# Attention's scores with dense queries as the stationary operand, stacked in two layouts, in a kernel of cross-attention and experts

## The chip, the cores and the metric

The kernel runs on one core of a Trainium2 chip. The metric is the device time of one execution in microseconds. Three runs of the kernel before took 798.74, 805.40 and 806.39 us; the median is 805.4 us. One more execution was profiled, and every row below is from it.

## What is computed

64 sequences of 128 tokens, 128 wide, attend to 64 contexts of 120 tokens each, in 16 heads of 8; then every token goes to 2 of 8 experts. All of it is in float32:

```python
x = x + xattn(layernorm(x), ctx, ctx, wq, bq, wk, bk, wv, bv, wo, bo)
#   scores = (qh . kh) / sqrt(8); probs = softmax(scores); concat(probs @ vh) @ wo.T + bo
x = x + ffn(layernorm(x), gate_w, expert_bias, w1, w2, w3)
#   scores = softmax(x @ gate_w.T); the 2 best of scores + expert_bias
#   each chosen expert: (silu(t @ w1[e]) * (t @ w3[e])) @ w2[e], t the token times its score; summed per token
```

## The kernel before

**Units of work.** A *half* is eight heads of one sequence (`g`, 128 of them), a *pair* is two sequences or four halves (`p`, 32), a *quad* is four sequences (`n`, 16). Attention runs as a software pipeline over quads, written out by hand on each engine: a loop over `n` calls steps with shifted numbers, as in `at(scores, 8 * n + 6, HALVES)`, which does nothing outside the range. An engine runs its list in order, and a step that waits holds up everything behind it on that engine.

**The way of a pair.** TensorE transposes the normed tokens and the context (`turn_inputs`) and projects queries and keys (`project`), one head's element to a partition. ScalarE and VectorE split each into a high and a low part (`high_q`, `low_q`, `high_k`, `low_k`, into `qk`), so that three products of parts give the float32 result. Since a head has only 8 elements, the three parts of several heads are stacked along the partitions: SyncE writes `qk` to DRAM (`write_rows`, into `head_rows`) and reads it back with six DMAs into `qs` (`stack_q`, L243) and three into `ks` (`stack_k`, L252). In that stack the queries are spread: the partitions of heads of one parity hold zeros for the other (`clear_queries`), while the keys are dense, so that a product of 64 partitions separates the two heads of a group by which copy of the queries it takes. The buffers of `qs` and `ks` are three deep.

**Two products of scores.** `scores(g)` (L1151) puts queries on partitions, eight products of 63 x 128 stationary queries with 120 keys, in two row tiles of 64 partitions. It is used for the maxima alone: VectorE reduces them (`maxima`, L577). Ahead of the eight products stands one product of ones that only keeps TensorE busy (`keep_clock_up`, L1109). The maxima are transposed on TensorE (`turn_maxima`), copied by ScalarE (`shifts`), written to DRAM by SyncE (`write_maxima`, L257) and read back as the 64th row of each stack of queries (`stack_maxima`, L263). `turned_scores(g)` (L1173) then puts keys on partitions: four products of 64 x 120 stationary keys with 256 queries, with the maximum subtracted by that row, since the keys hold a row of ones there. ScalarE takes the exponentials (`exps`, L970), and `mix` (L1191) multiplies them with the values.

**The rest of a quad.** `turn_back`, `denominators`, `divide`, `turn_heads`, `out_proj`, `residual` finish attention; a second norm, `turn_normed`, `logits` and a chain of small VectorE steps choose the experts. `ranks` (L1229, L1232) counts with ten small products which row of its expert's list each token takes. GpSimd scales the rows (`gated_rows`) and scatters them to DRAM (`send`).

**SyncE's queue.** SyncE issues every DMA of attention in the order written: `write_rows`, the loads of x and of the context, `write_maxima`, `stack_k`, `stack_maxima`, `stack_q`, and one piece of expert weights a quad. In the profile, SPq rows are such issues: the time an issue holds SyncE, not the transfer. After attention it writes padding rows and the table of tiles and loads the experts' tokens.

**The experts.** 142 tiles of 128 tokens go through `up`, `gated`, `turn_hidden`, `down`, and GpSimd scatters the results; the change leaves these steps as they are, but for the buffers that their tokens and results share with the stacks.

Of the kernel before, what the change touches and what calls it, by code (L numbers as in the profile page):

```python
# [6 lines left out]
F32 = mybir.dt.float32  # L7
# [24 lines left out]
def build(nc, x, ctx_in, wqT, bq, wkT, bk, wvT, bv, woT, bo, gateT, ebias, w1, w2, w3, out):  # L32
# [26 lines left out]
    qk_dram = nc.dram_tensor("head_rows", [2, P, 4 * P + 4 * K], F32, kind="Internal").ap()  # L59
# [6 lines left out]
    with ExitStack() as stack:  # L66
# [11 lines left out]
        wq_s, wk_s, wv_s, wo_s = (sb(n, [P, D]) for n in ("wq_s", "wk_s", "wv_s", "wo_s"))  # L78
        gate_s = sb("gate_s", [P, E])
        bq_s, bk_s, bqs_s = sb("bq_s", [P, 1]), sb("bk_s", [P, 1]), sb("bqs_s", [P, 1])  # L80
# [15 lines left out]

        x_s, c_s = sb("x_s", [P, 3, 2 * D]), sb("c_s", [P, 3, 2 * D])
# [7 lines left out]
        qk = sb("qk", [P, 2, 4 * P + 4 * K], F32R)  # L105
        QH, QL, KH, KL = slice(0, 2 * P), slice(2 * P, 4 * P), slice(4 * P, 4 * P + 2 * K), slice(4 * P + 2 * K, 4 * P + 4 * K)
        qs, ks = sb("qs", [P, 3, 4, 2, 2, P], F32R), sb("ks", [P, 3, 4, 2 * K], F32R)
# [5 lines left out]
        xn2, xn2T = sb("xn2", [P, 2, 4, D]), sb("xn2T", [P, 4 * P])  # L113
        lmax, ex, esum, rsum = sb("lmax", [P, 4]), sb("ex", [P, 4, E]), sb("esum", [P, 4]), sb("rsum", [P, 4])
        prb, biased = sb("prb", [P, 4, E]), sb("biased", [P, 4, E])
        top, topi = sb("top", [P, 4, 8]), sb("topi", [P, 4, 8], U32)
        chosen = sb("chosen", [P, 2, 5, 2, E], BF16)
# [3 lines left out]
        rows = sb("rows", [P, 2, 2, ROW])  # L121
# [15 lines left out]
        old_q = qs[:, :, :, :, :, :].rearrange("p r s e b q -> p r (s e b q)").bitcast(F32)  # L137
        xs = old_q[:, 2, 0:NX * ROW].rearrange("p (q r) -> p q r", q=NX)
# [11 lines left out]
        both = old_q[:, 0:2, :].rearrange("p r n -> p (r n)").rearrange("p (y g k d) -> p y g k d", y=YB, g=LG, k=2)  # L150
# [7 lines left out]
        def xT_b(t):  # L158
# [5 lines left out]
        ready, bo_p, bo_ready = (sem(n) for n in ("ready", "bo_p", "bo_ready"))  # L164
# [5 lines left out]
                     "lmax lsub ex esum rsum prb biased top topi chosen gate_w gates pos row_of place_w places "  # L170
# [3 lines left out]
        qk_out, nm_out, nm_in = sem("qk_out"), sem("nm_out"), sem("nm_in")  # L174
        stacked_q, stacked_k = sem("stacked_q"), sem("stacked_k")
# [11 lines left out]
        N_WEIGHTS, N_LATE, N_CONSTS, N_READY = 7, 5, 18, 3  # L187
        PIECES = 2 * E
        STACK_Q, STACK_K = 16 * 6, 16 * 3
# [11 lines left out]
        def three_passes(eng, out, lhs, rhs, **where):  # L201


            (lh, ll), (rh, rl) = lhs, rhs
            eng.matmul(out, lh, rh, start=True, stop=False, **where)  # L205
            eng.matmul(out, lh, rl, start=False, stop=False, **where)  # L206
            return eng.matmul(out, ll, rh, start=False, stop=True, **where)  # L207

# [6 lines left out]
        def _(eng):  # L215
# [12 lines left out]
            def write_rows(p):  # L228
                eng.wait_ge(c.ql, p + 1)
                eng.wait_ge(c.kl, p + 1)  # L230
                if due(p - 1):
                    eng.wait_ge(stacked_q, STACK_Q * (p - 1))
                    eng.wait_ge(stacked_k, STACK_K * (p - 1))
# [12 lines left out]
            def stack_k(p):  # L246
# [1154 lines left out]
```

## Time and profile before

| what | value |
|---|---|
| median of three runs | 805.4 us |
| profiled execution | 798.06 us |
| its span, first to last instruction | 796.3 us |
| mean granted TensorE clock | 0.953 |
| first attention rows written to DRAM | 24.1 us |
| last maxima read back | 440.5 us |
| first load of experts' tokens | 459.9 us |
| DMA | 96.85 MB, 103,795 packets |

The span is cut in the rows below into the start, attention, a short passage and the experts. Busy times are of one core. An engine's busy time leaves out its DMA issues and semaphore instructions, so SyncE has no busy time at all on the page; what it does is read from the lengths of its issues and from what it waited for.

### The profile page before, as it was taken

The page shows a single profiled execution, that of the slowest core. Times are in us where ns is not written, and L with a number is a line of the kernel's source. Part 1 is how long each engine was busy: PE and PEld are TensorE (multiplying, and loading weights), DVE is VectorE, ACT ScalarE, POOL GpSimd, SP SyncE. Part 2 cuts the span into 40 slices and gives each one's busy share as a digit, 9 for nine tenths or more (in the row PEclk, how much of TensorE's full clock was granted, in tenths as well). Part 3 has the DMA queues.
Part 4 walks back from the last instruction along what each step waited for, and adds up shares of the span by engine and source line. Part 5 has one row for each costly group of instructions (what it writes and reads, how often), then busy time and mean ns, then how long its engine had stood idle before and what let it go on. Part 6 is the DMA issues. An engine that isn't in the chain of part 4 may idle for free.

```text
span 796.3 us, 23781 instructions
## 1 busy us (share of the span) xinstructions
PE 719.1 (90%) x7089; PEld 587.9 (74%) x7089; DVE 496.0 (62%) x1435; ACT 422.9 (53%) x960; POOL 421.5 (53%) x654
## 2 busy tenths in 40 slices
PE   0679999999899999999999769999999999999991
PEld 0356666676677777676666459999999899999991
DVE  3354757777577777667567435656655555568863
ACT  1225667777577777677575535454444344444440
POOL 5401222667567666666636535766766444444541
PEclk9976999999899999999899879999999999999996
DMA  2444444565566656666453121222222232157724
GB/s 56 136 119 121 121 146 144 151 184 153 154 173 182 169 144 161 167 159 161 115 148 80 50 54 52 82 68 72 75 74 69 71 92 67 49 161 234 218 74 159
DMA packets 103795, 96.85 MB, mean 122 GB/s; under 512 B 16174, under 2 KB 93362, under 8 KB 103608
## 3 DMA queue, kind: packets, MB, share of 16 engines
q1 hardware_dynamic: 86584, 74.26, 35.5%
q0 software_dynamic: 8640, 16.87, 6.3%
q10 hardware_dynamic: 8448, 4.20, 1.8%
q8 instruction: 63, 1.03, 0.5%
q14 instruction: 60, 0.49, 0.2%
HBM read 55.46 MB, written 40.72 MB: 121 GB/s over the span
## 4 chain that ended last, share of the span: by engine, by line
PE 69%; DMA 11%; SPq 7%; issue 4%; DVE 4%; ACT 2%; POOL 1%; POOLq 0%; DVEq 0%; ACTq 0%
PE u_b L1346 12%; PE score_b L1151 7%; PE u_b L1191 6%; PE m_a L1336 5%; PE turned_b L1173 4%; PE score_b L1109 4%; DMA head_rows<-qk 3%; PE score_b L205 3%; PE turned_b L207 3%; PE score_b L207 3%; PE turned_b L206 3%; PE turned_b L205 3%; PE score_b L206 3%; DVE nm L577 2%; PE m_a L1135 2%
## 5 line engine op out<-in xcount | busy, mean ns | idle before, releaser
L508 POOL DMA_INDIRECT expert_results<-v,qs x142 | 143.2, 1008 | 132.1 <-ACT v L1055 104.7
L577 DVE TENSOR_REDUCE nm<-score_b 128x8 f32<-128x960 f32 x128 | 148.2, 1158 | 98.7 <-PE score_b L1151 95.2
L477 POOL DMA_INDIRECT expert_rows<-rows,places x128 | 128.0, 1000 | 69.2 <-POOL rows L467 45.3
L970 ACT ACTIVATE pT<-turned_b 120x1024 f32<-120x1024 f32 x128 | 130.8, 1022 | 60.0 <-PE turned_b L1173 42.3
L813 DVE TENSOR_TENSOR v<-turned_b,v 128x352 f32<-128x352 f32 x142 | 74.4, 524 | 109.8 <-ACT v L1050 109.7
L1050 ACT ACTIVATE v<-score_b 128x352 f32<-128x352 f32 x142 | 65.9, 464 | 141.5 <-PE turned_b L207 141.5
L1346 PE MATMUL u_b<-w_s,v 128*128 (+1 forms) x852 | 121.0, 278 | 2.8 <-DVE v L819 1.8
L1346 PEld LDWEIGHTS u_b<-w_s,v 128*128 128x128 f32 (+1 forms) x852 | 106.0, 191 | 11.0 <-issue 7.3
L1151 PEld LDWEIGHTS score_b<-ks,qs 63*128 63x128 f32 x1024 | 70.3, 196 | 38.3 <-issue 38.3
L1151 PE MATMUL score_b<-ks,qs 63*128 63x120 f32 x1024 | 88.4, 294 | 0.0
L1191 PE MATMUL u_b<-pT,v 120*32 120x128 f32 x2048 | 86.3, 288 | 0.3 <-ACT pT L970 0.2
L819 DVE COPY v<-m_a 128x384 f32<-128x384 f32 x142 | 78.1, 550 | 5.6 <-PE m_a L1336 4.7
L1173 PE MATMUL turned_b<-qs,ks 64*120 64x256 f32 x512 | 64.0, 330 | 11.6 <-DMA qs<-maxima 9.3
L440 POOL TENSOR_SCALAR ve<-mv 128x2 f32<-128x2 f32 (+1 forms) x48 | 11.1, 232 | 117.6 <-DVE mv L556 83.7
L1336 PE MATMUL m_a<-ident,v 128*128 128x128 f32 (+1 forms) x426 | 70.0, 272 | 0.0
L1109 PE MATMUL score_b<-ones 128*128 128x512 bf16 x143 | 56.5, 415 | 8.3 <-DVE nm L577 8.1
L1191 PEld LDWEIGHTS u_b<-pT,v 120*32 120x32 f32 x2048 | 50.1, 112 | 18.2 <-issue 6.5
L205 PE MATMUL score_b<-w_h,qk 128*128 x142 | 58.2, 410 | 0.9 <-DVE qk L826 0.9
L1173 PEld LDWEIGHTS turned_b<-qs,ks 64*120 64x120 f32 x512 | 39.2, 191 | 25.5 <-DMA qs<-maxima 11.2
L1055 ACT ACTIVATE v<-u_b 128x128 f32<-128x128 f32 x142 | 39.5, 278 | 32.8 <-PE u_b L1346 13.7
L465 POOL TENSOR_TENSOR rows<-xn,gates 128x256 f32<-128x256 f32 x64 | 40.0, 625 | 23.0 <-DVE gates L680 15.4
L1336 PEld LDWEIGHTS m_a<-ident,v 128*128 128x128 f32 (+1 forms) x426 | 49.3, 136 | 0.0
(142 smaller groups left out, 1407.1 us busy)
## 6 DMA issues: line engine op xcount, KB each, us to landing
head_rows<-qk SPq DMA_DIRECT2D x32, 496.0 KB
qs<-head_rows SPq DMA_DIRECT2D x192, 64.0 KB
ks<-head_rows SPq DMA_DIRECT2D x96, 120.0 KB
qs<-expert_rows SPq DMA_DIRECT2D x142, 64.5 KB, 1.9
qs<-expert_results SPq DMA_DIRECT2D x16, 512.0 KB, 4.2
x_s<-in_x SPq DMA_DIRECT2D x32, 128.0 KB
out<-x ACTq DMA_DIRECT2D x16, 256.0 KB, 2.6
c_s<-in_ctx_in SPq DMA_DIRECT2D x32, 120.0 KB
```

The lines of the kernel that those rows point to most:

```text
L205: eng.matmul(out, lh, rh, start=True, stop=False, **where)
L477: eng.indirect_dma_start(xs_dram[n >= EARLY], bass.IndirectOffsetOnAxis(ap=places[:, n % 2, u, k:k + 1], axis=0), rows[:, h, k, :], None). ...
L508: eng.indirect_dma_start(y_dram[i], bass.IndirectOffsetOnAxis(ap=where, axis=0), y_s[:, q, :], None, bounds_check=2 * T_OF[i] - 1, oob_is_ ...
L577: eng.tensor_reduce(nm[:, p % 2, :].rearrange("p (a h n u) -> p a h n u", a=2, h=2, u=2)[:, :, h, :, u], score_b[:, :, 0:4 * K].rearrange( ...
L819: eng.tensor_copy(hidT[:, h, :, :], hT_b[:, 0:HC * P].rearrange("p (c t) -> p c t", c=HC)).then_inc(f.hT_e, 1)
L970: eng.activation(pT[0:K, g % 2 * 1024:g % 2 * 1024 + 1024].rearrange("k (a t) -> k a t", a=2), turned_b[0:K, :, :], ACT.Exp).then_inc(c.ex ...
L1109: eng.matmul(into[:, :], ones[:, :], ones[:, 0:1].broadcast_to((P, 512)), start=True, stop=True)
L1151: ins = eng.matmul(score_b[:, a, n * K:n * K + K], qs[rows_a, p % 3, s, e, u, :], ks[rows_a, p % 3, s, u * K:u * K + K], start=True, stop= ...
L1173: ins = eng.matmul(turned_b[0:K, a, n * 2 * P:n * 2 * P + 2 * P], ks[rows_a, p % 3, s, u * K:u * K + K], qs[rows_a, p % 3, s, :, u, :], st ...
L1191: ins = eng.matmul(u_b[VW * n:VW * n + VW, col:col + P], v1[0:K, w:w + VW], pT[0:K, t:t + P], start=(e == 0), stop=(e == 1), tile_position ...
L1336: ins = eng.transpose(hT_b[0:CHUNK[k], k * P:k * P + P], hid[:, h, k * P:k * P + CHUNK[k]], ident[:, :])
L1346: ins = eng.matmul(y_b[:, 0:D], hidT[0:CHUNK[k], h, k, :], w2_s[0:CHUNK[k], k, bass.ds(e * D, D)], start=(k == 0), stop=(k == HC - 1))
```

## The change

Scores for the maxima now take a dense stack of queries (`qd`) as the stationary operand and a spread stack of keys (`k2`), with the keys of two heads side by side, so that a product has 240 columns and a half has four products. The turned scores keep their form, with dense keys (`kd`) and spread queries (`q2`). So both queries and keys are stacked twice. Each stack is two buffers deep. The columns of the projections are put in another order on the chip, so that four rows of `head_rows` that belong to one partition follow one another, and a stacking DMA moves rows of 4 KB; the keys are padded from 240 to 256 columns. The biases, in the same order, are turned by two small products at the start. `ranks` multiplies the sum of a token's two choices (`picked`), five products in place of ten. The rows that GpSimd scatters have four buffers, not two, and are made one sequence ahead. Every engine's list has a new order; scores now run eight halves ahead of the turned scores, where it was six. Semaphores of overlapping DMAs are split in two by the pair's parity.

```diff
-    qk_dram = nc.dram_tensor("head_rows", [2, P, 4 * P + 4 * K], F32, kind="Internal").ap()
+    qk_dram = nc.dram_tensor("head_rows", [3, 4, P, 2 * P], F32, kind="Internal").ap()
...
-        qs, ks = sb("qs", [P, 3, 4, 2, 2, P], F32R), sb("ks", [P, 3, 4, 2 * K], F32R)
+        qd, k2 = sb("qd", [P, 2, 4, 2, P], F32R), sb("k2", [P, 2, 2, 4, W], F32R)
+        q2, kd = sb("q2", [P, 2, 2, 4, 2, P], F32R), sb("kd", [P, 2, 4, W], F32R)
...
-        rows = sb("rows", [P, 2, 2, ROW])
+        rows = sb("rows", [P, 4, 2, ROW])
...
             def write_rows(p):
...
-                eng.dma_start(qk_dram[p % 2], qk[:, p % 2, :].bitcast(F32)).then_inc(qk_out, 16)
-
-            def stack_q(p):
-                eng.wait_ge(qk_out, 16 * (p + 1))
-                if due(4 * p - 8): eng.wait_ge(c.ST, 4 * p - 8)
-                eng.wait_ge(cleared_q, min(p + 1, 3))
-                parts = qk_dram[p % 2].rearrange("(s x e) c -> e x s c", x=16, e=2)
-                for t, cols in enumerate((QH, QL, QH)):
+                eng.dma_start(qk_dram[p % 3].rearrange("t p c -> p t c"),
+                              qk[:, p % 2, :].rearrange("p (t c) -> p t c", t=4).bitcast(F32)).then_inc(qk_out[p % 2], 16)
+
+            def stack_scores(p):
+                eng.wait_ge(qk_out[p % 2], 16 * nth(p))
+                if due(4 * p - 4): eng.wait_ge(c.S, 4 * p - 4)
+                eng.wait_ge(cleared_q, 2 * min(p + 1, 2))
+                for t, part in enumerate((0, 1, 0)):
+                    eng.dma_start(qd[t:P:4, p % 2, :, :, :].rearrange("p s b q -> p (s b q)").bitcast(F32),
+                                  qk_dram[p % 3, part].rearrange("(x s) c -> x (s c)", s=4)).then_inc(scores_in[p % 2], 16)
+                for t, part in enumerate((2, 2, 3)):
                     for e in range(2):
-                        eng.dma_start(qs[4 * e + t:P:8, p % 3, :, e, :, :].rearrange("p s b q -> p s (b q)").bitcast(F32),
-                                      parts[e, :, :, cols]).then_inc(stacked_q, 16)
-
-            def stack_k(p):
...
-                for t, cols in enumerate((KH, KH, KL)):
-                    eng.dma_start(ks[t:P:4, p % 3, :, :].bitcast(F32), parts[:, :, cols]).then_inc(stacked_k, 16)
+                        eng.dma_start(k2[4 * e + t:P:8, p % 2, e, :, :].rearrange("p s c -> p (s c)").bitcast(F32),
+                                      qk_dram[p % 3, part].rearrange("(x e s) c -> e x (s c)", e=2, s=4)[e]
+                                      ).then_inc(scores_in[p % 2], 16)
+
+            def stack_turned(p):
+                eng.wait_ge(qk_out[p % 2], 16 * nth(p))
+                if due(4 * p - 4): eng.wait_ge(c.ST, 4 * p - 4)
+                eng.wait_ge(cleared_q, 2 * min(p + 1, 2))
+                for t, part in enumerate((2, 2, 3)):
+                    eng.dma_start(kd[t:P:4, p % 2, :, :].rearrange("p s c -> p (s c)").bitcast(F32),
+                                  qk_dram[p % 3, part].rearrange("(x s) c -> x (s c)", s=4)).then_inc(turned_in[p % 2], 16)
+                for t, part in enumerate((0, 1, 0)):
+                    for e in range(2):
+                        eng.dma_start(q2[4 * e + t:P:8, p % 2, e, :, :, :].rearrange("p s b q -> p (s b q)").bitcast(F32),
+                                      qk_dram[p % 3, part].rearrange("(x e s) c -> e x (s c)", e=2, s=4)[e]
+                                      ).then_inc(turned_in[p % 2], 16)
...
             for n in range(-6, QUADS + 6):
-                at(write_rows, 2 * n + 6, PAIRS)
...
+                at(write_maxima, 2 * n - 3, PAIRS)
+                at(stack_scores, 2 * n - 1, PAIRS)
+                at(stack_maxima, 2 * n - 3, PAIRS)
+                at(load_c, 2 * n + 1, PAIRS, 1)
+                at(write_rows, 2 * n, PAIRS)
+                at(load_piece, n - 2, QUADS)
+                at(load_x, 2 * n + 4, PAIRS, 1)
+                at(stack_turned, 2 * n - 2, PAIRS)
+                at(write_maxima, 2 * n - 2, PAIRS)
+                at(stack_scores, 2 * n, PAIRS)
+                at(stack_maxima, 2 * n - 2, PAIRS)
+                at(write_rows, 2 * n + 1, PAIRS)
+                at(load_c, 2 * n + 2, PAIRS, 1)
+                at(stack_turned, 2 * n - 1, PAIRS)
+                at(load_x, 2 * n + 5, PAIRS, 1)
                 later(n)
...
             def scores(g):
...
-                for n in range(4):
-                    s, e = 2 * h + n // 2, n % 2
+                for n in range(2):
+                    s = 2 * h + n
                     for a in range(2):
                         rows_a = slice(64 * a, 64 * a + 63)
-                        ins = eng.matmul(score_b[:, a, n * K:n * K + K], qs[rows_a, p % 3, s, e, u, :],
-                                         ks[rows_a, p % 3, s, u * K:u * K + K],
+                        ins = eng.matmul(score_b[:, a, n * 2 * K:n * 2 * K + 2 * K], qd[rows_a, p % 2, s, u, :],
+                                         k2[rows_a, p % 2, :, s, u * K:u * K + K],
                                          start=True, stop=True, tile_position=(64 * a, 0))
...
             def turned_scores(g):
...
                 if g % 4 == 0:
-                    eng.wait_ge(nm_in, 16 * (p + 1))
+                    eng.wait_ge(turned_in[p % 2], STACK * nth(p))
+                    eng.wait_ge(nm_in[p % 2], 16 * nth(p))
...
-                eng.wait_ge(c.chosen, n + 1)
+                eng.wait_ge(c.picked, n + 1)
...
-                for k in range(2):
-                    eng.matmul(m_b[:, 4 * E:9 * E], before[:, :], picked[:, :, k, :], start=(k == 0), stop=False)
+                eng.matmul(m_b[:, 4 * E:9 * E], before[:, :], picked[:, n % 2, :, :], start=True, stop=False)
                 for b in range(4):
-                    for k in range(2):
-                        ins = eng.matmul(m_b[:, (5 + b) * E:9 * E], ones[:, :],
-                                         picked[:, b:b + 1, k, :].broadcast_to((P, 4 - b, E)),
-                                         start=False, stop=(b == 3 and k == 1))
+                    ins = eng.matmul(m_b[:, (5 + b) * E:9 * E], ones[:, :],
+                                     picked[:, n % 2, b:b + 1, :].broadcast_to((P, 4 - b, E)),
+                                     start=False, stop=(b == 3))
...
-            for n in range(-6, QUADS):
-                at(scores, 8 * n + 6, HALVES)
-                at(turned_scores, 8 * n, HALVES)
...
+            for n in range(-6, QUADS + 6):
                 at(turned_scores, 8 * n + 1, HALVES)
                 at(mix, 8 * n, HALVES)
+                at(scores, 8 * n + 9, HALVES)
...
```

## Rows read from the trace of the kernel before

**Rows 1.** The page's first part: busy time, share of the span and instructions.
```profile
PE 719.1 (90%) x7089; PEld 587.9 (74%) x7089; DVE 496.0 (62%) x1435; ACT 422.9 (53%) x960; POOL 421.5 (53%) x654
```

**Rows 2.** Windows: span, length, engines' busy time (x instructions), clock, DMA share, GB/s.
```profile
24.00:80.00 56.00, 47.52 (x323) 30.17 (x323) 24.51 (x42) 20.39 (x41) 9.10 (x23) 0.79 0.46 132
120.00:400.00 280.00, 269.54 (x3311) 194.18 (x3309) 200.28 (x648) 196.63 (x365) 178.43 (x320) 0.97 0.60 158
462.00:796.00 334.00, 309.75 (x2340) 299.39 (x2340) 201.05 (x534) 140.46 (x444) 177.41 (x194) 0.97 0.35 99
...
720.00:760.00 40.00, 39.89 (x292) 37.19 (x290) 33.11 (x73) 16.57 (x55) 20.12 (x19) 1.00 0.75 223
```

**Rows 3.** Groups by line, TensorE, 120 to 400 us: count, busy, mean, idle.
```profile
L1109 PE MATMUL score_b<-ones 128*128 128x512 bf16 x89 | 34.5, 388 | 1.3 <-DVE nm L577 1.3
```

**Rows 4.** Waits, TensorE, 120 to 400 us: total, times, longest.
```profile
PE turned_b L1173 <- DMA qs<-maxima: 8.9, 9, 2.1
```

**Rows 5.** Waits, SyncE's queue, 120 to 400 us, all of them.
```profile
SPq L249 <- PE turned_b L1173: 32.2, 22, 2.3
SPq L257 <- ACT nm_s L965: 22.4, 18, 3.8
SPq L252 <- DMA head_rows<-qk: 7.1, 5, 2.2
SPq L263 <- DMA maxima<-nm_s: 1.2, 3, 0.7
```

**Rows 6.** DMA issues on SyncE by line: ns shortest/median/longest, first and last start.
```profile
L243 SPq DMA_DIRECT2D qs<-head_rows x192: 563/595/1653, 29.1 to 425.3; - x192
L252 SPq DMA_DIRECT2D ks<-head_rows x96: 597/612/1545, 27.0 to 420.8; - x96
L263 SPq DMA_DIRECT2D qs<-maxima x32: 492/514/538, 52.6 to 440.5; - x32
L366 SPq DMA_DIRECT2D qs<-expert_results x16: 331/431/1239, 699.8 to 785.4; - x16
L353 SPq DMA_DIRECT2D qs<-expert_rows x142: 288/338/917, 459.9 to 759.8; - x142
```

**Rows 7.** Timeline of SyncE's queue, one `stack_q`: start, duration.
```profile
268.77 3.77 SPq L243 DMA_DIRECT2D qs<-head_rows  x6
```

**Rows 8.** Groups by line, TensorE, whole span: the products that change and their neighbour.
```profile
L1151 PE MATMUL score_b<-ks,qs 63*128 63x120 f32 x1024 | 88.4, 294 | 0.0
...
L1173 PE MATMUL turned_b<-qs,ks 64*120 64x256 f32 x512 | 64.0, 330 | 11.6 <-DMA qs<-maxima 9.3 <-ACT pT L970 2.1
...
L1232 PE MATMUL m_b<-chosen,ones 128*128 128x32 bf16 (+3 forms) x128 | 5.5, 172 | 0.0
L1229 PE MATMUL m_b<-chosen,before 128*128 128x40 bf16 x32 | 3.5, 188 | 0.0
```

**Rows 9.** Groups by line and form, VectorE, 120 to 400 us: a small addition.
```profile
L647 DVE TENSOR_TENSOR biased<-prb,eb_b 128x32 f32<-128x32 f32 x11 | 1.9, 175 | 0.0
```

**Rows 10.** DMA, 120 to 400 us: packets and bytes.
```profile
DMA packets 44163, 44.35 MB, mean 158 GB/s; under 512 B 6328, under 2 KB 39908, under 8 KB 44068
```

**Rows 11.** Timeline, start: GpSimd's fill of the keys, TensorE's first product.
```profile
5.49 2.50 POOL L420 MEMSET ks<- 128x2880 f32 x1
...
12.00 0.77 PE L1102 MATMUL m_c<-wo_s,bv_s 128*128 128x128 f32 x2 [12.00 <-DMA eb_b<-in_ebias]
```

**Rows 12.** Waits, SyncE's queue, 24 to 441 us, the four of stacks and maxima.
```profile
SPq L257 <- ACT nm_s L965: 45.0, 28, 7.2
SPq L249 <- PE turned_b L1173: 44.4, 29, 3.0
SPq L252 <- DMA head_rows<-qk: 10.6, 7, 2.2
...
SPq L263 <- DMA maxima<-nm_s: 4.3, 5, 2.0
```

More of the change, by code:

```diff
@@ L207, in three_passes, with wait_rows_out @@
             return eng.matmul(out, ll, rh, start=False, stop=True, **where)
+        def wait_rows_out(eng):
+            for h in range(2):
+                eng.wait_ge(qk_out[h], 16 * PAIRS // 2)
         def settled(eng):
@@ new lines, in _ @@
+                at(ex_sum, n - 2, QUADS - 2)
+                at(stats2, 4 * n - 2, B - 4)
+                at(share, n - 2, QUADS - 2)
+                at(stats1, 4 * n + 14, B)
+                at(stats2, 4 * n - 1, B - 4)
+                at(probabilities, n - 2, QUADS - 2)
+                at(bias, n - 2, QUADS - 2)
+                at(var2, 4 * n - 3, B - 4)
+                at(maxima, 8 * n + 11, HALVES)
+                at(best, 4 * n - 8, B - 8)
+                at(best, 4 * n - 7, B - 8)
@@ new lines, in _ @@
+            for n in range(-6, QUADS + 6):
+                at(normalise2, 4 * n - 5, B - 8)
+                at(exps, 8 * n + 1, HALVES)
+                at(high_q, 2 * n + 4, PAIRS)
+                at(high_k, 2 * n + 4, PAIRS)
+                at(normed, n - 2, QUADS - 2)
+                at(heads, 2 * n - 1, PAIRS - 2)
+                at(exps, 8 * n + 2, HALVES)
+                at(router, n - 2, QUADS - 2)
+                at(normalise1, 4 * n + 10, B)
+                at(normalise1, 4 * n + 11, B)
+                at(exps, 8 * n + 3, HALVES)
+                at(context, 2 * n, PAIRS - 1)
+                at(values, 2 * n + 4, PAIRS)
+                at(exps, 8 * n + 4, HALVES)
+                at(high_part, n, QUADS)
+                at(shifts, 2 * n + 2, PAIRS)
+                at(inputs, 2 * n + 5, PAIRS)
+                at(exps, 8 * n + 5, HALVES)
+                at(high_k, 2 * n + 5, PAIRS)
+                at(high_q, 2 * n + 5, PAIRS)
+                at(exps, 8 * n + 6, HALVES)
+                at(normalise1, 4 * n + 12, B)
+                at(heads, 2 * n, PAIRS - 2)
+                at(normalise2, 4 * n - 4, B - 8)
+                at(exps, 8 * n + 7, HALVES)
+                at(normalise1, 4 * n + 13, B)
+                at(normalise2, 4 * n - 3, B - 8)
+                at(normalise2, 4 * n - 2, B - 8)
+                at(context, 2 * n + 1, PAIRS - 1)
+                at(values, 2 * n + 5, PAIRS)
+                at(exps, 8 * n + 8, HALVES)
+                at(shifts, 2 * n + 3, PAIRS)
+                at(inputs, 2 * n + 6, PAIRS)
@@ L1100, in _ @@
             eng.wait_ge(consts, N_CONSTS)
+            eng.wait_ge(ready, 4)
+            for i in range(2):
+                ins = eng.matmul(m_b[:, i:i + 1], b_turned[:, i, :], ident[0:1, 0:1], start=True, stop=True)
+            ins.then_inc(bias_p, 1)
             eng.wait_ge(late_weights, 16 * N_LATE)
@@ L1295, in _ @@
                 at(mix, 8 * n + 7, HALVES)
-                at(project, 2 * n + 5, PAIRS)
+                at(values, 2 * n + 5, PAIRS)
+                at(turned_scores, 8 * n + 8, HALVES)
+                at(scores, 8 * n + 16, HALVES)
+                at(turn_back, 2 * n + 1, PAIRS - 1)
+                at(turn_maxima, 2 * n + 3, PAIRS)
+                at(turn_inputs, 2 * n + 6, PAIRS)
             eng.wait_ge(table, 32)
```

395 lines of the change are left out of this document (162 added, 233 removed).

## The prediction

> **What bounds the kernel now.** I read the page first, for the engines' shares [rows 1]: TensorE is busy 90% of the span, the others 53 to 62%. The windows [rows 2] then split the span: attention from about 24 to 441 us, the experts from 462 on. The change touches only attention, so the experts' 334 us are left alone. In 120 to 400 us TensorE is busy 269.5 of 280 us and VectorE, ScalarE and GpSimd 200, 197 and 178 us, so attention looks bound by TensorE. The clock filler of `scores` runs once per half of a sequence and gives the pace [rows 3]: 89 halves in 280 us, 3.146 us each, 12.58 us for a pair (four halves). Little of that is idling; the wait that stands out is for the maxima's round trip through DRAM [rows 4], 8.9 us in 22.25 pairs, 0.40 us a pair.
>
> The engine that the page's busy shares leave out is SyncE, whose queue issues every DMA of attention in a written order. Its waits in the same 280 us [rows 5] add up to 62.9 us, 2.83 us a pair. So of 12.58 us SyncE spends 9.75 us issuing: it has 22% left. One issue is not short [rows 6]: a stacking DMA of queries takes 595 ns, one of keys 612 ns, and six in a row take 3.77 us [rows 7], so with (3.77 - 6 x 0.595) / 5 = 0.04 us between them; I take 0.045. A pair's nine stacking DMAs thus cost 6 x 0.595 + 3 x 0.612 + 9 x 0.045 = 5.81 us, and everything else on SyncE 9.75 - 5.81 = 3.94 us.
>
> **The change part by part.**
>
> *Scores.* Eight products of 120 columns in a half become four of 240. Now eight cost 88.4 / 128 = 0.691 us of busy time; the nearest row for the new ones are four products of 256 columns at 64.0 / 128 = 0.500 us [rows 8]. That takes 0.19 us off a half, 0.76 us off a pair. Bounds: nothing (if the columns alone counted, since 960 columns stay 960 per half) and 0.35 us a half (if the number of products alone counted). I take the row of the 256 columns, which has the same row tiling and half the stationary loads.
>
> *Ranks.* Ten products a quad become five: (3.5 + 5.5) / 16 = 0.56 us [rows 8], half of it gone, 0.14 us a pair. VectorE gains one addition per quad, nearest row 175 ns [rows 9], 0.09 us a pair beside 80 us of idle time in 280: nothing. If VectorE were the bound it would be 16 x 0.175 = 2.8 us.
>
> *Lead.* Scores run eight halves ahead of the turned scores rather than six, so the round trip of the maxima gets about 3 us more; I count its 0.40 us a pair as gone, if SyncE issues in time: in the new order nine issues of `stack_scores`, 5.0 us by the price below, stand between a pair's `write_maxima` and `stack_maxima`, where three did. TensorE alone could then go at 12.58 - 0.76 - 0.14 - 0.40 = 11.28 us a pair.
>
> *The two layouts.* This is the term that decides. Dense queries with spread keys (`stack_scores`: 3 + 6 DMAs) and dense keys with spread queries (`stack_turned`: 3 + 6): 18 stacking DMAs a pair in place of 9, all still on SyncE, in front of the maxima's and the loads' DMAs. What one costs depends on a form that the trace lacks: 16 or 32 partitions that step by 8 or 4, with one unbroken row of 4 KB on both sides. Rows near it [rows 6]: the old stacking at 595 ns (same steps, but four pieces a partition); the maxima's row into qs at 514 ns (steps of 64 partitions, one unbroken row each); the experts' results at 431 ns (4 KB rows, no step); the experts' tokens at 338 ns (short rows, no step). I take 514 ns: it alone has both the step and the unbroken row, though only two partitions. Ends 338 and 612 ns. Then SyncE needs 3.94 + 18 x (0.514 + 0.045) = 14.0 us a pair. That is over TensorE's 11.28, so SyncE sets the pace, 1.42 us slower than now. The row write into DRAM now goes in four pieces of 1 KB a partition; I leave it at its price, the issue being one as before. With two buffers rather than three, `stack_scores` waits for the scores two pairs back, and the maxima's and rows' DMAs queue behind it; while SyncE is late that wait is over before it is reached, and if TensorE sets the pace it leaves a pair's 11.3 us for 5 us of issues: nothing.
>
> The Trainium skill speaks the other way here: "DMA: Bandwidth & Descriptors", section "Issuing engines are not separate DMA queues", says that the sequencer's time for starting a DMA is usually small relative to the DMA itself. Taken so, the 18 issues would be hidden, and the time would be that of the first rival below; the trace here does not agree, with 595 ns of issue for 64 KB and 78% of a pair spent issuing.
>
> *Bytes.* A pair writes 512 rather than 496 KB of rows and stacks 1,536 rather than 744 KB. Over 22.25 pairs that is 18 MB on top of 44.35 MB [rows 10], 62 MB. At the present rate per busy time (0.60 of the engines for 158 GB/s [rows 2]) that would be a share of 0.84; at the rate of the stage that loads 4 KB rows (0.75 for 223 GB/s [rows 2]) it would be 0.75. Busier, not full.
>
> *Start, rows, end.* Four memsets of spread queries and keys replace three on VectorE in its idle start. GpSimd fills 4,096 columns rather than 2,880, 2.50 us now [rows 11]: about 1.1 us more, ending near 9.3 us, and TensorE starts at 12.0 us on a load [rows 11], so nothing; without that cover 1.1 us. Two bias loads in place of four come off SyncE's start and a small chain of products and copies comes on: nothing. Rows of the expert stage with four buffers free GpSimd, which isn't the bound: nothing. SyncE's last steps (padding rows, tile table) keep their place behind the last maxima; SyncE being late, they are late with it, which the sum by pairs holds.
>
> **Sum.** 31 pairs x 1.42 us = 44 us. Cross-check over the whole stretch: SyncE's main waits from 24 to 441 us are 104.3 us [rows 12], 62.9 of them in the middle [rows 5], so some 41 us lie in the two ends, where latency rules. In all SyncE is asked for 32 x (14.0 - 9.75) = 136 us more than now and has 104 us of waits to fill; 32 us over if it never waited, 32 + 20 = 52 us if half the ends' waits stay. Against the profiled execution (798.06 us, span 796.3) 44 us give 842 us; the median of the three runs, 805.4, lies 7 us higher, and I say **845 us**, between the two.
>
> **The rivals.**
>
> *Issuing is cheap enough (faster).* Place: SyncE's 18 stacking issues. Price: it decides below 362 ns, where 3.94 + 18 x (p + 0.045) falls under TensorE's 11.28 us. At 338 ns SyncE needs 10.8 us, TensorE sets the pace, and 31 x 1.30 = 40 us go: 758 us; 765 us against the median. For it: the rows at 338 ns, and old descriptors in four pieces that the new ones haven't. Against it: every row with stepped partitions takes 514 ns or more. The rule of the Trainium skill quoted above would give this case. Chance 0.24.
>
> *An issue costs what dense 4 KB rows cost (no change).* At 431 ns SyncE needs 3.94 + 18 x 0.476 = 12.5 us a pair, today's 12.58. TensorE's gain is then all spent waiting for stacks: 796 us, 803 against the median. For it: the same row length. Against: no step there. Chance 0.14.
>
> *It costs more than the issue (much slower).* Old price of 600 ns, 15.5 us a pair: 31 x 2.97 = 92 us, 890 us; with TensorE waiting in each pair, the granted clock would also fall below the 0.97 of 120 to 400 us (it was 0.79 in 24 to 80 us, where TensorE was busy 47.5 of 56 us [rows 2]). Chance 0.08 for 890 us or over.
>
> *The products don't get cheaper.* If four of 240 columns cost what eight of 120 do, TensorE stays at 12.0 us a pair. Under my forecast that changes nothing, as SyncE is slower; in the first rival it would leave 31 x 0.54 = 17 us of the gain. It is within that rival's chance.
>
> **How the numbers follow.** Forecast 0.54: SyncE's queue becomes the bound at 480 to 590 ns an issue, 13.4 to 15.4 us a pair, so 823 to 885 us, 820 to 888 with the runs' spread. The whole range, 765 to 890 us, reaches down to the first rival's time, leaving about a tenth out on either side. About 1% (8 us) is what can be told from no change. Slower by over that: 0.54 + 0.08 = 0.62. Within: the second rival but for its edges, 0.12. Faster: 0.24 and those edges, 0.26.
>
> **What would show it.** Right: SyncE's waits in the steady stretch nearly gone; stacking issues near 0.51 us, 18 a pair; the filler's pace near 3.5 us a half; TensorE idle before `scores` and `turned_scores`, released by the stacking DMAs; score products near 0.5 us a half. Wrong: stacking issues under 0.4 us, with SyncE still waiting for TensorE or the maxima; then the pace follows TensorE. An issue of 0.43 us with the pace unchanged is the second rival. DMA queues near full share with issues stretched to a microsecond would be a cause that I price at little.

## The result: 898 us, 12% slower

The changed kernel takes 898.15 us (median of ten runs, 896.33 to 907.65) against 801.41 us for the kernel before (ten runs beside them, 797.68 to 806.39): a ratio of 1.123, interval [1.118, 1.127]. The profiled execution took 898.21 us, 100 us more than that of before. The forecast was 845 us, with a range to 890: the direction and the place were right, the size was not. Every ratio is taken over fast executions alone (some run a per cent or two longer at a lower granted clock), so it can lie some tenths of a per cent from the ratio of the medians beside it.

**Where the time went.** The page's busy shares after the change:

```profile
PE 729.3 (81%) x6501; PEld 585.8 (65%) x6501; DVE 505.1 (56%) x1457; ACT 417.0 (47%) x960; POOL 425.0 (47%) x656
```

The windows of the changed kernel (span, length, engines' busy time, clock, DMA share, GB/s):

```profile
24.00:80.00 56.00, 37.99 (x211) 21.75 (x211) 22.34 (x40) 15.59 (x32) 9.24 (x23) 0.82 0.48 142
120.00:400.00 280.00, 222.19 (x2261) 155.01 (x2260) 162.24 (x511) 151.53 (x288) 138.56 (x247) 0.84 0.63 176
```

Against [rows 1, 2]: in 120 to 400 us every engine does less in the same time. TensorE falls from 269.5 to 222.2 us, and so do the three others. No engine became busier there, so what became the bound is not on this line of the page. The DMA engines went from a share of 0.60 to 0.63 only. The filler, which runs once a half and so gives the pace, ran 70 times in 280 us, where it ran 89 times [rows 3]: 4.0 us a half, 16.0 us a pair, where it was 12.58 us.

```profile
L1135 PE MATMUL score_b<-ones 128*128 128x512 bf16 x70 | 30.0, 428 | 0.0
```

31 pairs of 3.42 us more would be 106 us. From the first row write to the last maxima read back, attention took 416 us before (24.1 to 440.5) and 515 us now (26.9 to 541.5), 98 of the 100 us. The experts are untouched.

**Who waits now.** All waits of TensorE in 120 to 400 us (total us, times, longest), to be held against [rows 4]:

```profile
PE turned_b L1197 <- issue: 56.7, 16, 6.5
PE m_a L1143 <- DMA c_s<-in_ctx_in: 0.8, 1, 0.8
```

All waits of SyncE's queue in the same stretch, where [rows 5] had four:

```profile
SPq L272 <- DMA head_rows<-qk: 0.5, 1, 0.5
```

SyncE waited 62.9 us before and waits 0.5 us now: it issues without a pause. TensorE, once per pair, stands 3.5 us on average in front of the turned scores. The profile puts "issue" there because it finds no semaphore event to name; the order of time finds the cause. First the chain of waits of the changed kernel, on TensorE's side (start, duration, what):

```profile
315.68 0.63 PE m_a L1161 x4
316.30 5.87 issue
322.17 0.78 PE turned_b L1197 x4
```

Then the timeline of its SyncE queue for the same moment (start, duration, line):

```profile
308.65 4.28 SPq L276 DMA_DIRECT2D q<-head_rows  x6
313.03 0.52 SPq L283 DMA_DIRECT2D maxima<-nm_s  x1
313.66 1.74 SPq L259 DMA_DIRECT2D qd<-head_rows  x3
315.44 3.75 SPq L263 DMA_DIRECT2D k<-head_rows  x6
319.31 0.53 SPq L290 DMA_DIRECT2D q<-maxima  x1
```

TensorE stops at 316.30 us. The maxima that it needs left for DRAM in an issue that ended at 313.55, but the DMA that brings them back is issued at 319.31, behind nine stacking DMAs for scores two pairs further on (5.5 us); it is issued by 319.84, and the turned scores start at 322.17. The timeline of TensorE has 15 such stops in 120 to 400 us, and all are alike: the turned scores start 1.6 to 2.5 us after the issue for the maxima ended, while the last issue for `q2` lies 8.6 to 11.3 us back. So it is the maxima that come last, and not the stacks. It is the caveat of the part "Lead", come true each pair.

**What an issue takes.** SyncE's issues by line (shortest/median/longest ns, first and last start), against [rows 6]:

```profile
L259 SPq DMA_DIRECT2D qd<-head_rows x96: 467/587/1700, 30.1 to 517.8; - x96
L263 SPq DMA_DIRECT2D k<-head_rows x192: 577/589/1749, 31.9 to 522.0; - x192
L272 SPq DMA_DIRECT2D kd<-head_rows x96: 448/590/1158, 49.4 to 535.2; - x96
L276 SPq DMA_DIRECT2D q<-head_rows x192: 471/590/1792, 51.7 to 539.0; - x192
L283 SPq DMA_DIRECT2D maxima<-nm_s x32: 373/522/577, 56.2 to 539.7; - x32
```

Unbroken rows of 4 KB brought next to nothing: 0.59 us where the old stacking took 0.595 and 0.612. The means matter more than the medians, since some issues take over a microsecond: added up over the timeline of 120 to 400 us, the 316 stacking issues take 207.7 us with the pauses inside each group, 0.657 us apiece and 11.9 us a pair; the 202 of before took 135.0 us, 0.668 apiece and 6.07 us a pair. The rest of SyncE's list is 16.0 - 11.9 = 4.1 us a pair, against 12.58 - 2.83 - 6.07 = 3.7.

### The profile page after: what moved, and what is told of

Read it like the earlier page. It is cut to its first block, busy times and chain, and to the rows that moved or that the text cites. A ratio compares the mean times of both kernels' runs of the same rounds, so it can differ in the third digit from the quotient of the medians.

```text
span 896.5 us, 22928 instructions
## 1 busy us (share of the span) xinstructions
PE 729.3 (81%) x6501; PEld 585.8 (65%) x6501; DVE 505.1 (56%) x1457; ACT 417.0 (47%) x960; POOL 425.0 (47%) x656
## 4 chain that ended last, share of the span: by engine, by line
PE 47%; SPq 32%; issue 9%; DMA 5%; DVE 2%; POOL 2%; ACT 2%; POOLq 0%; DVEq 0%; ACTq 0%
PE u_b L1367 10%; SPq L276 9%; SPq L263 8%; PE m_a L1357 5%; SPq L272 4%; SPq L259 4%; PE u_b L1215 3%; PE score_b L217 2%; PE turned_b L1197 2%; PE turned_b L219 2%; PE score_b L218 2%; PE turned_b L218 2%; PE score_b L219 2%; PE turned_b L217 2%; PE score_b L1176 2%
## 5 line engine op out<-in xcount | busy, mean ns | idle before, releaser
L537 POOL DMA_INDIRECT expert_results<-v,qd x142 | 142.9, 1006 | 132.3 <-ACT v L1079 103.3
L1197 PE MATMUL turned_b<-q,kd 64*120 64x256 f32 x512 | 72.4, 365 | 96.9 <-issue 92.2
L1197 PEld LDWEIGHTS turned_b<-q,kd 64*120 64x120 f32 x512 | 44.1, 211 | 119.7 <-issue 116.7
L1215 PE MATMUL u_b<-pT,v 120*32 120x128 f32 x2048 | 83.8, 289 | 1.1 <-ACT pT L994 1.1
L1176 PE MATMUL score_b<-k,qd 63*128 63x240 f32 x512 | 70.7, 358 | 0.0
L1176 PEld LDWEIGHTS score_b<-k,qd 63*128 63x128 f32 x512 | 43.7, 211 | 38.6 <-issue 38.6
L1135 PE MATMUL score_b<-ones 128*128 128x512 bf16 x143 | 60.9, 445 | 6.9 <-DVE nm L620 4.7
L491 POOL TENSOR_TENSOR rows<-xn,gates 128x256 f32<-128x256 f32 x64 | 42.2, 659 | 19.1 <-DVE gates L729 18.7
```

The lines of the kernel that those rows point to most:

```text
L537: eng.indirect_dma_start(y_dram[i], bass.IndirectOffsetOnAxis(ap=where, axis=0), y_s[:, q, :], None, bounds_check=2 * T_OF[i] - 1, oob_is_ ...
L1176: ins = eng.matmul(score_b[:, a, n * 2 * K:n * 2 * K + 2 * K], qd[rows_a, p % 2, s, u, :], k2[rows_a, p % 2, :, s, u * K:u * K + K], start ...
L1197: ins = eng.matmul(turned_b[0:K, a, n * 2 * P:n * 2 * P + 2 * P], kd[rows_a, p % 2, s, u * K:u * K + K], q2[rows_a, p % 2, :, s, u, :], st ...
L1215: ins = eng.matmul(u_b[VW * n:VW * n + VW, col:col + P], v1[0:K, w:w + VW], pT[0:K, t:t + P], start=(e == 0), stop=(e == 1), tile_position ...
```

## The experiments

Two theories stand at the start. **A**: SyncE's time to issue, count by price, sets the pace of attention. **B**: the doubled bytes do, or some other cost of the transfers, and SyncE's queue is only where it shows. From e3 on the question becomes what sets the pace once SyncE is relieved. Times are medians of four to ten executions, or of one where that is said. They stand beside those of the kernel before on the same chip, which took 796 to 804 us.

**e1, half the bytes in as many DMAs.**

```diff
-  eng.dma_start(qd[t:P:4, p % 2, :, :, :]...,   qk_dram[p % 3, part].rearrange("(x s) c -> x (s c)", s=4))
+  eng.dma_start(qd[t:P:4, p % 2, 0:2, :, :]..., qk_dram[p % 3, part].rearrange("(x s) c -> x (s c)", s=4)[:, 0:2 * W])
   (kd, k2 and q2 likewise)
```

> The changed kernel with the same 18 stacking DMAs a pair, each moving half a row (2 KB rather than 4 KB): two of a partition's four groups of heads are left out of the stacks. Theory A (SyncE's queue is the bound by the number of its issues times their price): issues stay at 0.59 us, a pair at 15.6 us, the time at 890 to 900 us. Rival B (the transfers are the bound and hold the issues up): half the stacked bytes, issues well under 0.59 us, 850 us or less.

Measured: 895.0 us in one execution (before: 796.05). Its window of 120 to 400 us:

```profile
120.00:400.00 280.00, 218.13 (x2292) 152.86 (x2290) 166.03 (x523) 151.83 (x290) 138.12 (x246) 0.87 0.49 127
```

Its issues of the line of `k2` (shortest/median/longest ns):

```profile
L263 SPq DMA_DIRECT2D k<-head_rows x192: 577/590/1480, 32.0 to 521.0; - x192
```

The DMA engines drop from 0.63 to 0.49 of their time and from 176 to 127 GB/s; the issue (0.590 us at the median, 0.658 in the mean) and the pace (70 halves in 280 us) stay. Bytes are not the cause.

**e2, as many DMAs and bytes, on neighbouring partitions.**

```diff
-  eng.dma_start(k2[4 * e + t:P:8, p % 2, e, :, :]...
+  eng.dma_start(k2[64 * e + 16 * t:64 * e + 16 * t + 16, p % 2, e, :, :]...
   (qd, kd and q2 likewise, the third DMA of qd and of kd into k2 and q2)
```

> The changed kernel with the same number of stacking DMAs and bytes, but each lands on neighbouring partitions (16 or 32 in a row) in place of every 8th or 4th; the stacks then hold the rows in the wrong places, so only the time counts. If the step is what an issue costs: 0.43 to 0.47 us in place of 0.59, a pair 12.7 to 13.4 us, 810 to 830 us. If the few partitions or the pace of such issues in a row cost it: 0.59 us still, about 898 us.

Measured: 826.66 us in one execution, against 898. The same window of e2:

```profile
120.00:400.00 280.00, 249.75 (x2755) 173.70 (x2753) 195.97 (x635) 180.82 (x346) 170.50 (x301) 0.93 0.78 213
```

And its issues of the same line:

```profile
L263 SPq DMA_DIRECT2D k<-head_rows x192: 407/420/1645, 31.4 to 441.2; - x192
```

Without the step from partition to partition an issue takes 0.42 us, 0.17 us less, and the mean over all stacking issues is 0.489 in place of 0.657 us: 18 x 0.168 = 3.0 us a pair. The pace went from 16.0 to 13.3 us a pair (84 halves); the sum gives that when SyncE's waits, 5.7 us in 280 and so 0.3 a pair, are added. So the price of an issue does set the pace, and the step is 0.17 us of it. The DMA engines carried 213 GB/s here, where the changed kernel moves 176: a second answer to theory B.

**e3, one issue in three of the scores' stacks.** The maxima need not be exact, as they cancel in the softmax; with only the high parts stacked, `stack_scores` has three DMAs, not nine.

```diff
-  for t, part in enumerate((0, 1, 0)):   (qd)
+  for t, part in enumerate((0,)):
-  for t, part in enumerate((2, 2, 3)):   (k2)
+  for t, part in enumerate((2,)):
```

> The changed kernel with scores for the maxima from the high parts alone: stack_scores issues 3 DMAs in place of 9 (the other stacked rows stay zero); TensorE's products keep their number and size. A softmax may be shifted by any number near the maximum, so the output stands. Theory A: 6 x 0.632 = 3.8 us off SyncE's 15.6 us a pair, 11.8 us, still a little over TensorE's 11.3: 898 - 31 x 3.8 = 780 us, faster than the kernel before. Rival B (bytes, a quarter of the stacked ones gone): 840 us or more. If TensorE with its halved clock sets the pace: no faster than 860 us.

Measured: 794.19 us against 796.05, ratio 1.001 [0.996, 1.006]: level with before, and some 100 us under the changed kernel. Its window:

```profile
120.00:400.00 280.00, 258.27 (x2903) 180.04 (x2903) 207.70 (x661) 191.82 (x365) 185.64 (x325) 0.96 0.65 182
```

The longest of its SyncE's waits there:

```profile
SPq L290 <- DMA maxima<-nm_s: 5.8, 6, 1.6
```

TensorE's groups by line there, the scores' products and the filler (count, busy, mean, idle):

```profile
L1176 PE MATMUL score_b<-k,qd 63*128 63x240 f32 x356 | 44.7, 329 | 0.0
L1135 PE MATMUL score_b<-ones 128*128 128x512 bf16 x89 | 35.0, 393 | 0.0
```

Six issues a pair fewer took 3.4 us off a pair (16.0 to 12.58). That it did not come to the 780 us expected has its reason on SyncE: all its waits together are 9.8 of 280 us, 0.4 a pair, so with 12 stacking issues (8.0 us by their mean of 0.666) and 4.1 us of other things it is still nearly full. The gain on TensorE is there and is not collected: 44.7 / 89 = 0.50 us a half for the scores, 0.69 before.

**e6, the kernel before with its nine stacking DMAs issued twice**, the second time into buffers that nothing reads.

```diff
+  def nine_more(p):   # after stack_q(p), the same nine reads of head_rows into spare and spare_k
```

> The kernel before with each pair's nine stacking DMAs issued a second time, into buffers that nobody reads; nothing else is changed. Theory A: 9 x 0.645 = 5.8 us more on SyncE, 9.75 + 5.8 = 15.55 us a pair against today's 12.58: 801 + 31 x 2.97 = 893 us. If the changed kernel is slow by its order or its products and not by its issues: 801 to 815 us.

Measured: 961.52 us in one execution. The filler ran 63 times in 120 to 400 us, so a pair took 17.8 us:

```profile
L1126 PE MATMUL score_b<-ones 128*128 128x512 bf16 x63 | 29.7, 472 | 4.2 <-DVE nm L594 4.2
```

Nine idle DMAs a pair, with none of the other edits, slow the old kernel by 165 us. It is 68 us more than the count by price gives, so here something is added. SyncE's waits in 120 to 400 us:

```profile
SPq L255 <- DMA head_rows<-qk: 16.8, 12, 2.1
SPq L252 <- PE turned_b L1190: 9.5, 6, 2.5
SPq L272 <- ACT nm_s L982: 6.2, 5, 2.7
```

And the window of e6:

```profile
120.00:400.00 280.00, 243.40 (x2344) 172.32 (x2335) 138.83 (x443) 140.17 (x257) 117.76 (x217) 0.76 0.58 154
```

SyncE still waits 33.0 us in 280, 2.1 us a pair. The other 15.7 us it issues, as the 15.55 us of the count have it, and 31 pairs of 2.1 us of waits are 65 of the 68 us. Why SyncE waits is open: the old order was not made for a late SyncE, and the granted clock is 0.76; the two were not tried apart.

**e4 and e5, x and context loaded by ScalarE's queue; and then no filler.** Both on e3.

```diff
-  at(load_c, ..., PAIRS, 1)        at(load_x, ..., PAIRS, 1)           (SyncE's list)
+  at(load_x, 2 * n + 7, PAIRS, 3)  at(load_c, 2 * n + 8, PAIRS, 3) ... (ScalarE's list)
-  keep_clock_up(16 if g == 0 else 1, score_b[:, 0, :])                 (e5 only)
+  if g == 0: keep_clock_up(16, score_b[:, 0, :])
```

> e3 with the loads of x and of the context (after the first three pairs) issued from ScalarE's queue. Theory A (SyncE's queue still set e3's pace of 12.56 us a pair): 0.53 + 0.50 us of issues and some 0.2 us of gaps and semaphores leave it, 11.3 us a pair, where TensorE by its own work stands too: 794 - 31 x 1.25 = 755 us, faster than the kernel before. Rival: in e3 TensorE or the halved clock set the pace: 785 us or more.

> e4 without the product of ones ahead of each half's scores (the sixteen at the start stay). If e4 is bound by TensorE: 0.3 us less a half, 1.2 us a pair, up to 37 us less than e4, unless the granted clock falls. If e4 is bound by SyncE's queue: as e4 within 1%. If the clock needs the filler: slower than e4.

Measured: e4 800.94 us against 803.53, 1.001 [0.997, 1.006]; e5 786.24, 0.985 [0.976, 0.994]. The 755 us expected of e4 were a miss. SyncE was relieved, as it waited 36 us in 280, but a new wait took its place (e4, the longest wait of TensorE):

```profile
PE score_b L1192 <- DVE nm L620: 20.8, 10, 3.3
```

And VectorE's longest wait:

```profile
DVE st L592 <- DMA x_s<-in_x: 29.2, 11, 3.9
```

VectorE was late with the maxima because its statistics waited 29 us for x, whose load ScalarE issued only after a step of its own had waited. A transfer moved to another queue takes over that queue's waits. Without the filler (e5) TensorE could make up part of that: 15 us less than e4 on the same chip, the granted clock at 0.90 in place of 0.97 in 120 to 400 us.

**e7, the three keys' DMAs of the turned scores issued by ScalarE**, and **e9, e7 without the filler.** Both on e3; x and context stay on SyncE, which has nine stacking issues left.

```diff
-  for t, part in enumerate((2, 2, 3)): eng.dma_start(kd[t:P:4, ...   (SyncE, in stack_turned)
+  def stack_keys(p): ... the same three                              (ScalarE, twice a quad, ahead of exps)
```

> e3 with the three stacking DMAs of dense keys (kd) issued from ScalarE's queue, the loads still on SyncE's. Theory A: 3 x 0.632 = 1.9 us off SyncE's 12.56, 10.7 us a pair; ScalarE 8.6 + 1.9 = 10.5 us; TensorE's 11.3 us sets the pace: 755 us. If an issue in ScalarE's list delays the exponentials, more: 770 to 790 us. Rival (the pace isn't SyncE's): 785 us or more.

> e7_keys_on_act without the clock filler that stands ahead of each half's scores. Theory A (with nine issues a pair on SyncE, TensorE and ScalarE set the pace): the filler's 0.39 us a half comes off, 1.5 us a pair, down to SyncE's 5.0 + 9 x 0.632 = 10.7 us: about 745 to 760 us if TensorE's clock holds. Rival (the filler pays for itself by the clock): the granted clock falls from 1.00 in 120 to 400 us to 0.90 or below and the time is 780 to 800 us.

Measured: e7 791.43 us against 803.53, 0.990 [0.981, 0.998]; **e9 778.85 us against 801.70, 0.974 [0.967, 0.980]**, which beats both kernels, though with six of the 18 stacking DMAs left out as in e3. The window of e7:

```profile
120.00:400.00 280.00, 247.59 (x2998) 181.46 (x3046) 213.73 (x695) 196.27 (x381) 186.38 (x329) 1.00 0.69 188
```

The window of e9:

```profile
120.00:400.00 280.00, 243.99 (x3019) 181.41 (x3019) 216.01 (x695) 197.33 (x384) 195.65 (x341) 0.97 0.68 190
```

The two largest waits of TensorE and of SyncE in e9, 120 to 400 us:

```profile
PE turned_b L1203 <- ACT pT L991: 26.9, 22, 2.1
PE m_a L1149 <- DMA c_s<-in_ctx_in: 3.3, 4, 1.4
SPq L287 <- DMA maxima<-nm_s: 12.8, 10, 2.6
SPq L280 <- ACT nm_s L986: 9.9, 9, 2.1
```

Half of the filler's records (46 of 92) are missing from e7's trace, as they are in e4, e8 and e12, so TensorE is busier there than the windows say. e7's time lies in the range of its rival, 785 us or more: SyncE waits again (48 us in 280 in e7), so it is no longer the bound alone. In both runs TensorE's longest wait is for ScalarE's exponentials, which now stand behind ScalarE's own issues (617 ns each). e9 runs at 11.8 us a pair (95 halves), not the 10.7 that SyncE alone would allow. Its time lies between the two cases expected: the clock fell from 1.00 to 0.97 only, and the exponentials hold TensorE where SyncE no longer does.

**e10, the kernel before without the filler**, a control for e5 and e9; and **e11, the changed kernel without it.** The edit is that of e5.

> The kernel before without the clock filler, as a control for e5 and e9: if taking the filler away is a gain by itself, it shows here. TensorE loses 0.39 us a half of 3.146: 1.55 us a pair, bounded by SyncE's 9.75 us of issues; if the clock holds, 760 us. If the clock falls as it did in e5 (0.97 to 0.90 in 120 to 400 us), no change, 790 to 805 us; if it falls to half in stretches, slower, 820 us or more.

> The changed kernel without the clock filler. Theory A (SyncE sets the pace): TensorE is given 0.43 us a half that it does not need; 16.0 us a pair stays, so 895 to 905 us, with the granted clock in 120 to 400 us below its 0.84. Rival (TensorE's work is still on the path in each pair): 4 x 0.43 = 1.7 us a pair less, about 845 us.

Measured: e10 816.16 us against 801.70, 1.020 [1.014, 1.026]; e11 898.38 us, 1.120 [1.114, 1.127]. The window of e10:

```profile
120.00:400.00 280.00, 258.22 (x3049) 194.79 (x3042) 186.27 (x617) 186.34 (x344) 171.34 (x309) 0.87 0.59 152
```

TensorE's wait that grew in e10:

```profile
PE turned_b L1173 <- DMA qs<-maxima: 19.3, 12, 2.7
```

The window of e11:

```profile
120.00:400.00 280.00, 214.21 (x2245) 159.10 (x2243) 164.09 (x524) 153.34 (x292) 138.28 (x247) 0.80 0.65 176
```

TensorE's wait that stays in e11:

```profile
PE turned_b L1197 <- issue: 61.1, 17, 5.6
```

In e11 127 products of 0.43 us are taken off TensorE, 55 us, and the time does not move (898.38 against 898.15). This agrees with the bound but is a weaker test than the 55 us suggest: in 120 to 400 us the filler's 30.0 us go and the other products take 22.0 us more, at a granted clock of 0.80 in place of 0.84, so that TensorE is spared 8.0 us; its waits grow from 57.5 to 63.7 us. e10 shows that dropping the filler is no gain by itself. In the old kernel it costs 2%: the clock falls from 0.97 to 0.87, and the wait for the maxima doubles [rows 4]. So dropping the filler pays where the queue is relieved, and not in the old kernel. Why the clock holds in e9 is not shown. It is not for want of pauses: TensorE's waits in 120 to 400 us add up to 34.7 us in e9 and to 21.7 in e10, and yet the granted clock is 0.97 in e9 and 0.87 in e10.

**e8 and e12, the whole change on three queues.** All 18 DMAs of a pair with all their bytes, twelve issued by SyncE, three of `kd` by ScalarE and three of `q2` by GpSimd; e12 issues GpSimd's two pairs later in GpSimd's order.

```diff
-  for e in range(2): eng.dma_start(q2[4 * e + t:P:8, p % 2, e, ...   (SyncE)
+  for e in range(1): ...                                            (SyncE)
+  def stack_queries(p): ... e = 1                                   (GpSimd)
   e8:  at(stack_queries, 2 * n + 8, PAIRS)   at(stack_queries, 2 * n + 9, PAIRS)
   e12: at(stack_queries, 2 * n + 6, PAIRS)   at(stack_queries, 2 * n + 7, PAIRS)
```

> The whole changed kernel with all 18 stacking DMAs of a pair, the same bytes and steps, but three of kd's issued by ScalarE and three of q2's by GpSimd, so that SyncE issues 12. Theory A (SyncE's time to issue sets the pace, whatever the other queues move): SyncE needs as much as with 12 issues before, 4.6 + 12 x 0.632 = 12.2 us a pair or the 12.56 us measured, so about 790 to 800 us, 100 us under the changed kernel and level with the kernel before; its waits in 120 to 400 us stay small. Rival B (18 transfers of such rows are too much for the DMA engines, whoever issues them): 14 to 16 us a pair, 850 to 900 us.

> e8_three_queues with GpSimd's three DMAs of q2 for a pair issued two pairs later in GpSimd's own order. In e8 GpSimd stood 13.6 us a quad in front of them, since it reached them before the turned scores had freed the buffer, and held up the scale factors that ScalarE and SyncE then waited for. Theory A (the count on SyncE sets the pace; e8 lost its time to that wait alone): all 18 DMAs of a pair are issued and all bytes moved, 12 of them by SyncE, and the pace is that of 12 issues, 12.2 to 12.6 us a pair, 785 to 805 us. Rival B (18 such transfers a pair are too much for the DMA engines, whoever issues them): 14 to 16 us a pair, 850 to 900 us, with little waiting left on GpSimd. Rival C (GpSimd still late or early there): GpSimd's wait in front of its DMAs remains, and the time lies between.

Measured: e8 974.73 us, 1.218 [1.210, 1.226]; e12 883.00 us, 1.100 [1.095, 1.106]. Both miss. In e8 GpSimd came to its DMAs before the turned scores had freed the buffer, stood there 121.9 of 280 us, and ScalarE waited 65.9 us for the scale factors queued behind:

```profile
POOL q L522 <- issue: 121.9, 15, 13.8
ACT xn L1022 <- POOL sh L472: 65.9, 7, 10.4
```

In e12 that wait is gone (6.7 us). The window of e12:

```profile
120.00:400.00 280.00, 226.49 (x2335) 160.73 (x2367) 165.63 (x541) 156.36 (x297) 168.92 (x309) 0.84 0.65 183
```

Its SyncE's three largest waits:

```profile
SPq L281 <- ACT nm_s L999: 28.4, 9, 4.4
SPq L251 <- DMA q<-head_rows: 15.9, 9, 2.9
SPq L236 <- ACT xn L968: 13.9, 8, 2.6
```

And its TensorE's largest wait:

```profile
PE m_a L1162 <- DMA c_s<-in_ctx_in: 21.5, 9, 4.5
```

A pair takes 15.6 us (18 in 280), and the time lies in the range of rival B. But SyncE waits 64.0 us of that stretch, 3.6 a pair, so it issues for 12.0 us, as theory A has it for twelve. What speaks against B is that the DMA engines carry less than in e2 (183 against 213 GB/s), and that a transfer of `q2` from SyncE lands 2.6 us after its issue at the median, where it took 2.4 us in e3 and 3.3 us in e9, both much faster. What is left is waits across engines: SyncE's row write for reads of three pairs back that GpSimd issued, SyncE's maxima for ScalarE, TensorE for a context that SyncE loads late. SyncE is relieved, but its written order seems not to be made for it. Which of these waits begins the ring was not separated, so that the whole change would pay with its stacks on several queues is not shown.

## Why the prediction was wrong

**SyncE as the bound: right.** The change doubles the stacking DMAs on a queue with 22% left, and the queue fills: waits of 62.9 us fall to 0.5. e1 (nothing won by sparing bytes), e2 (2.7 us a pair by shorter issues) and e3 (3.4 us a pair by sparing six of them) show it from three sides, and e11 (nothing lost or won with TensorE at a lower clock and without the filler) agrees.

**The price of an issue: the step that failed.** "I take 514 ns: it alone has both the step and the unbroken row." Measured: 590 ns at the median and 0.657 us with pauses and long issues, where the sum had 0.559. Those 0.098 us, 18 times a pair, are 1.8 of the 2.0 us by which 16.0 exceeds the 14.0 us predicted; the other 0.2 is in the rest of the list (4.1 against 3.9 us), where for one the maxima's write rose from 339 to 522 ns at the median. Of the 1.8 us, 1.4 are the price at the median: with 590 ns the sum gives 15.4 us a pair and 885 us, still inside the range. The other 0.4 are issues of over a microsecond and pauses, which the sum had at 0.045 us each. I had the unbroken row down as what makes an issue cheaper, and it is worth nothing here: four pieces and one piece a partition cost the same. The partition step is the dear part, 0.17 us by e2, and of it the two-partition row at 514 ns was no fair sample. The nearest row was the old stacking itself, with the same step over as many partitions. By its mean, 0.668 us, and the 3.7 us of other work that goes with it, the same sum gives 18 x 0.668 + 3.7 = 15.7 us a pair, and 31 x 3.1 = 97 us: within 4 us of the measured 100. That is the third rival's working (600 ns, 15.5 us a pair), to which I gave a chance of 0.08.

**Medians in a sum.** Six in a row "take 3.77 us" [rows 7] was one clean group. The 202 stacking issues of that stretch took 135.0 us, 6.07 us a pair and not 5.81. A median leaves out the few issues of over 1 us, and a full queue has no slack in which to hide them.

**The rule of the Trainium skill.** That the time to start a DMA is usually small relative to the DMA ("DMA: Bandwidth & Descriptors", section "Issuing engines are not separate DMA queues") was set against this trace rightly. One issue is indeed shorter than its transfer (0.59 us against some 2.4 us to landing for `q2`), but 18 of them follow one another on one queue while their transfers overlap. The Trainium skill has the other case too: in "Perfetto Trace Analysis", section "What 'DMA-bound' means", a kernel can be bound on the sequencer of the engine that issues, with large descriptors as the remedy. The first half is this case. The remedy is not, as far as the runs go: the size of the rows, halved in e1, changed no issue.

**Products of scores: right.** 0.50 us a half was predicted, and e3 has 44.7 / 89 = 0.50 at a clock of 0.96. In the changed kernel the whole span has more, at the lower clock:

```profile
L1176 PE MATMUL score_b<-k,qd 63*128 63x240 f32 x512 | 70.7, 358 | 0.0
...
L1253 PE MATMUL m_b<-picked,ones 128*128 128x32 bf16 (+1 forms) x64 | 3.9, 172 | 0.0
L1251 PE MATMUL m_b<-picked,before 128*128 128x40 bf16 x16 | 3.0, 190 | 0.1
```

It is 70.7 / 128 = 0.55 us a half here, under 0.69 all the same [rows 8]. The ranks went from 9.0 to 6.9 us, 0.13 us a quad and 0.07 a pair, half of what I counted. Neither counts while SyncE is the bound.

**The maxima's round trip: wrong.** The longer lead was to remove 0.40 us a pair, "if SyncE issues in time". It doesn't, and the wait is 3.2 us a pair (56.7 / 17.5) in the place of 0.40. The sign that I gave, TensorE released by the stacking DMAs, was off as well: the maxima release it.

**Bytes: right.** "Busier, not full": 0.63 of the engines at 176 GB/s, below the 0.75 to 0.84 given for a faster pace. **Start, experts:** the first row write came 2.8 us later than before (26.9 against 24.1 us), where I had nothing; the experts were untouched.

**Clock.** The forecast left it at its level. Waiting once a pair, TensorE was granted 0.84 in 120 to 400 us, 0.97 before. While SyncE sets the pace this costs nothing, as e11 shows at 0.80 and the same time.

## What to carry to other kernels

An engine that only issues DMAs has no busy time on the page: add up the lengths of its issues, by means and not medians, and hold them against the pace, before a change adds to its list. Take the price of a new DMA from the row whose partition pattern is the same, not from the one whose rows are as long. In these runs relieving a full queue paid only where the other queue's own order let the transfer go on time: three keys' DMAs on ScalarE brought 1%, three queries' DMAs on GpSimd made new waits.

## What the runs showed that I had not expected

- Of these stacking DMAs the partition pattern, not bytes or pieces, sets the length of the issue. Into every fourth or eighth partition it is 0.59 to 0.61 us with one piece of 4 KB a partition, one of 2 KB (e1) or four of about 1 KB (before); into neighbouring partitions it is 0.40 to 0.43 us (e2, 4 KB).
- Products that only keep TensorE busy have opposite signs in two kernels with the same work: without them the old kernel lost 2.0% (clock 0.97 to 0.87 in 120 to 400 us), the one with the relieved queue went from 0.990 to 0.974 of the old time (clock 1.00 to 0.97), each ratio against the old kernel on its own chip.
- A DMA of `q2` from GpSimd's software queue held GpSimd 0.55 us in the mean (e12; spans on GpSimd are rough in these profiles), no longer than the same DMA held SyncE:

```profile
L522 POOL DMA_DIRECT2D q<-head_rows x55 | 30.0, 548 | 6.7 <-issue 6.7
```
